# Last layers in chunks of 512 tokens, started inside the last attention frame

**Profiler page.** One profiled execution on the slowest core, in us unless ns is written; L12 is line 12 of the kernel. 1 busy time (PEld: TensorE's weight loads), 2 busy tenths in 40 slices (PEclk: granted clock), 3 DMA queues, 4 the chain that ended last, 5 costly groups with the idle time before them and its releaser, 6 DMA issues.

```text
span 1793.0 us, 28055 instructions
## 1 busy us (share of the span) xinstructions
PE 1598.6 (89%) x10499; PEld 636.6 (36%) x10499; DVE 1341.1 (75%) x2027; ACT 1274.5 (71%) x2062; POOL 960.1 (54%) x658
## 2 busy tenths in 40 slices
PE   5999999999999999999999999975777999999853
PEld 2444333433343333333343334324621222222212
DVE  5777777777777777777777777769589888888418
ACT  4877787778778777877787877854253877777841
POOL 2898777777777777777777777840000001111110
PEclk9999999999999999999999999997686999999976
DMA  4100011011111110101010110000010000000000
GB/s 122 23 22 21 24 35 24 20 27 32 25 22 26 27 30 21 24 22 38 21 24 24 32 24 20 23 8 1 1 42 1 14 14 14 14 14 14 14 14 24
DMA packets 50433, 42.34 MB, mean 24 GB/s; under 512 B 26021, under 2 KB 39242, under 8 KB 50298
## 3 DMA queue, kind: packets, MB, share of 16 engines
q1 hardware_dynamic: 50298, 40.55, 9.4%
HBM read 20.27 MB, written 1.31 MB: 12 GB/s over the span
## 4 chain that ended last, share of the span: by engine, by line
PE 55%; DVE 21%; issue 14%; ACT 7%; POOL 1%; DMA 1%; SPq 0%; ACTq 0%; POOLq 0%; DVEq 0%
PE PS L1420 14%; PE PS L1396 12%; PE PS L1408 11%; DVE nmx L1011 8%; PE PS L1742 4%; PE PS L1444 4%; ACT ering L734 3%; DVE mxp L1286 2%; PE PS L1463 2%; PE PS L1709 2%; DVE on L1041 2%; DVE yT L1053 2%; PE PS L1726 2%; PE PS L1684 1%; ACT ering L910 1%
## 5 line engine op out<-in xcount | busy, mean ns | idle before, releaser
L1011 DVE TENSOR_REDUCE nmx<-PS 128x1 f32<-128x1024 f32 x512 | 625.6, 1222 | 248.8 <-PE PS L1397 248.4
L557 POOL TENSOR_TENSOR ering<-ering 128x1024 f32<-128x1024 f32 x256 | 603.5, 2357 | 21.4
L734 ACT ACTIVATE ering<-PS,nmx 128x1024 f32<-128x1024 f32 x512 | 571.3, 1116 | 40.7 <-DVE nmx L1011 40.4
L1396 PE MATMUL PS<-region 64*128 64x512 f16 x1536 | 420.3, 381 | 18.1 <-ACT ering L734 13.7
L555 POOL TENSOR_SCALAR ering<-ering,rho 128x1024 f32<-128x1024 f32 x256 | 286.5, 1119 | 252.6 <-DVE rho L1020 251.7
L1397 PE MATMUL PS<-region 64*128 64x512 f16 x1536 | 420.3, 381 | 0.0
L1408 PE MATMUL PS<-ident,ering 128*128 128x128 f32 x2048 | 334.5, 286 | 15.6 <-ACT t L745 7.4
L1286 DVE TENSOR_REDUCE mxp<-PS 128x2 f32<-128x1024 f32 x256 | 303.4, 1219 | 45.5 <-PE PS L1726 39.7
L1408 PEld LDWEIGHTS PS<-ident,ering 128*128 128x128 f32 x2048 | 217.6, 141 | 295.2 <-issue 98.4
L910 ACT ACTIVATE ering<-PS 128x1024 f32<-128x1024 f32 x256 | 258.3, 1024 | 89.6 <-PE PS L1709 82.3
L1396 PEld LDWEIGHTS PS<-region 64*128 64x128 f16 x1536 | 104.9, 94 | 286.8 <-ACT ering L734 171.7
(11 more groups left out here) (287 smaller groups left out, 1863.5 us busy)
## 6 DMA issues: line engine op xcount, KB each, us to landing
region<-region SPq DMA_DIRECT2D x64, 256.0 KB, 3.6
osb<-scr SPq DMA_DIRECT2D x32, 128.0 KB, 3.3
rcp<-scr SPq DMA_DIRECT2D x32, 128.0 KB, 3.3
rcp<-scr SPq DMA_DIRECT2D x64, 64.0 KB, 2.0
x<-in_L_attn_X SPq DMA_DIRECT2D x4, 256.0 KB, 3.3
wq_raw<-in_L_attn_Wq SPq DMA_DIRECT2D x16, 64.0 KB, 3.2
wk_s<-in_L_attn_Wk SPq DMA_DIRECT2D x16, 64.0 KB, 1.9
wo_s<-in_L_attn_Wo SPq DMA_DIRECT2D x32, 32.0 KB, 2.6
```

What stands on the lines that cost most here:

```text
L557: P.tensor_tensor(e1, e1, e2, ALU.subtract).then_inc(s_sub_ok, 1)
L734: A.activation((E1, E2)[p][s % 4], PS[:, bank:bank + 2, :].rearrange("p a b -> p (a b)"), ACT.Exp, bias=nmx[:, 2 * s + p:2 * s + p + 1], s ...
L1011: V.tensor_reduce(nmx[:, 2 * s + p:2 * s + p + 1], PS[:, bank:bank + 2, :].rearrange("p a b -> p (a b)"), AX.X, ALU.max, negate=True).then ...
L1396: MM(PS[:, bank, :], top[0:64, ql, q], KT[b][0:64, p, kl, :], start=(j == 0), stop=(j == 2))
```

**Starting point.**

| what | value |
|---|---|
| time, median of 3 (lowest to highest) | 1793.45 us (1793.15 to 1796.05) |
| profiled execution: time; span | 1794.79 us; 1793.0 us |
| busy share of PE, DVE, ACT, POOL | 89%, 75%, 71%, 54% |
| first and last score matmul of the last frame (L1709) | 1680.22 and 1722.29 us |
| last round trip and projection: sums copied out (L884) to `yT` added (L674) | 1724.96 to 1739.54 us |
| first transpose of the last layers to the end | 1739.6 to 1793.0 us |
| 1640 to 1680 us: PE, DVE, ACT busy of 40.00 us; granted clock | 36.80, 34.42, 31.01; 1.00 |
| 1700 to 1716 us: PE, DVE, ACT busy of 16.00 us; granted clock | 12.71, 0.25, 11.76; 0.89 |
| 1730 to 1745 us: the same, of 15.00 us | 5.72, 1.68, 1.88; 0.50 |
| 1776 to 1793 us: the same, of 17.00 us | 0.00, 14.00, 0.00; 0.60 |

**Reference program.**

```python
def _L1_attn_ref(x, ...):                       # 16 heads of 8
    scores = jnp.einsum('bthd,bshd->bhts', q, k) * scale
    attn = jax.nn.softmax(scores, axis=-1)
    out = jnp.einsum('bhts,bshd->bthd', attn, v).reshape(B, T, C)
    return out @ wo_w.T + wo_b

def _L1_ffn_ref(x, W_r, W_k, W_v, mu_r, mu_k):
    x_prev = jnp.concatenate([jnp.zeros((B, 1, C), x.dtype), x[:, :-1, :]], axis=1)
    xr = mu_r * x + (1.0 - mu_r) * x_prev
    xk = mu_k * x + (1.0 - mu_k) * x_prev
    r = jax.nn.sigmoid(jnp.einsum('btc,dc->btd', xr, W_r))
    k_act = jnp.square(jax.nn.relu(jnp.einsum('btc,dc->btd', xk, W_k)))
    return r * jnp.einsum('btc,dc->btd', k_act, W_v)

x = x + _L1_attn_ref(_layernorm(x), ...)
x = x + _L1_ffn_ref(_layernorm(x), ...)
```

**Patch.** Chunk j is 512 tokens: 0 and 1 are batch 0, 2 and 3 batch 1. Each stage of the last layers is done by chunk. Chunk 0 and the beginning of chunk 1 run on VectorE and TensorE inside the last frame (steps 2 to 28), the rest of chunk 1 and chunk 2 up to its second transpose beside the last round trip, and chunk 3 behind it. In the last frame scores use two PSUM pairs in place of three, and two other banks hold the small results. The norm's root comes from VectorE steps (`inverse`, eleven small instructions) and not from ScalarE. PSUM is read by VectorE for the mix and the square; ScalarE applies Sigmoid itself, so that the addition of 1 and the reciprocal are gone; GpSimd adds x for chunks 0 to 2. In all frames ScalarE's copy of the sums (`copy_out1`) moves ahead of the exponential of its step, a small transpose (`spread1`) moves from step 4 to step 3, and the output projection of a half frame is made in two halves of 256 columns, in two steps.

```diff
+        def score_pair(n, t):
+
+            return 2 * (t % 2) if n == last1 - 1 else turns1(64 * (n + 1) + 2 * t + 1)
+
+        BZ, BX, BK, BR, BO4 = (4, 4, 0, 6), (5, 5, 1, 2), (4, 4, 0, 6), (2, 3, 1, 2), (4, 5, 0, 3)
...
+            for j in range(3):
+                pool.wait_ge(s_om_ok, j + 1)
+                at = slice(4 * j, 4 * j + 4)
+                P.tensor_tensor(t3[:, at, :], t3[:, at, :], x[:, at, :], ALU.add).then_inc(s_o_ok, 1)
 
...
+            def open_r(j):
+                act.wait_ge(s_r_mm, j + 1)
+                A.activation(t1[:, 4 * j:4 * j + 4, :].rearrange("p a b -> p (a b)"), PS[:, BR[j], :],
+                             ACT.Sigmoid).then_inc(s_r_ev, 1)
+
             for n in range(-1, last1 + 1):
                 for t in range(32):
+                    if t == 3 and n >= 1:
+                        copy_out1(2 * n - 1)
+                    if t == 19 and 0 <= n < last1:
+                        copy_out1(2 * n)
                     if 0 <= n < last1:
                         c = 32 * n + t
                         act.wait_ge(s_scores1, c + 1)
                         if c >= 8:
                             act.wait_ge(s_pv1, 15 * ((c - 8) // 16) + 2 * ((c - 8) % 16 // 2) + 1)
-                        at = turns1(64 * (n + 1) + 2 * t + 1)
+                        at = score_pair(n, t)
                         A.activation(ering[:, c % 8, :, :], PS[:, at:at + 2, :], ACT.Exp,
                                      scale=SCALE1).then_inc(s_exps1, 1)
-                    if t == 3 and n >= 1:
-                        copy_out1(2 * n - 1)
-                    if t == 4 and 0 <= n < last1:
+                    if t == 3 and 0 <= n < last1:
                         ct_copy1(2 * n + 1)
-                    if t == 19 and 0 <= n < last1:
-                        copy_out1(2 * n)
                     if t == 19 and n + 1 < last1:
                         ct_copy1(2 * (n + 1))
+                    if t == 15 and n == last1:
+                        open_r(0)
+                        open_r(1)
                     if t == 15 and n >= 1:
                         copy_y1(2 * n - 1)
                     if t == 31 and 0 <= n < last1:
                         copy_y1(2 * n)
-            root()
-            for i in range(4):
-                act.wait_ge(s_x4t_mm, i + 1)
-                A.activation(xT[:, 512 * i:512 * i + 512], PS[:, 4 + i, :], ACT.Copy).then_inc(s_x4t_ev, 1)
-            for i in range(4):
-
-                act.wait_ge(s_k_mm, i + 1)
-                A.activation(yT[:, 512 * i:512 * i + 512], PS[:, i, :], ACT.Relu).then_inc(s_k_ev, 1)
-            for i in range(4):
-                act.wait_ge(s_r_mm, i + 1)
-                A.activation(t1[:, 4 * i:4 * i + 4, :].rearrange("p a b -> p (a b)"), PS[:, 4 + i, :], ACT.Exp,
-                             scale=-1.0).then_inc(s_r_ev, 1)
+            open_r(2)
+            open_r(3)
...
+            def norm4(j):
+
+                at = slice(4 * j, 4 * j + 4)
+                dve.wait_ge(s_z1t_mm, j + 1)
+                link(V.tensor_tensor(x[:, at, :], x[:, at, :], PS[:, BZ[j], :].rearrange("p (i c) -> p i c", c=128),
+                                     ALU.add))
+                moments(lambda i: x[:, i, :], 4 * j, 4 * j + 4)
+                for i in range(4 * j, 4 * j + 4):
+                    ins = V.tensor_scalar(t1[:, i, :], x[:, i, :], mv[:, i, 0:1], rstd[:, i:i + 1], ALU.subtract,
+                                          ALU.mult)
+                ins.then_inc(s_x4_ok, 1)
+
+            def mix(j):
+
+                lo, hi = HF * j, HF * j + HF
+                dve.wait_ge(s_x4t_mm, j + 1)
+                if j == 0:
+                    dve.wait_ge(s_stv_ok, last1)
+                link(V.tensor_copy(xT[:, lo:hi], PS[:, BX[j], :]))
+                first = lo + (1 if j % 2 == 0 else 0)
+                for mu, om, dst, done in ((MUK, OMK, flat(t3), s_xk_ok), (MUR, OMR, flat(va), s_xr_ok)):
+                    link(V.tensor_scalar(dst[:, lo:hi], xT[:, lo:hi], cols[:, mu:mu + 1], None, ALU.mult))
+                    V.scalar_tensor_tensor(out=dst[:, first:hi], in0=xT[:, first - 1:hi - 1], scalar=cols[:, om:om + 1],
+                                           in1=dst[:, first:hi], op0=ALU.mult, op1=ALU.add).then_inc(done, 1)
+
+            def square(j):
+                at = slice(HF * j, HF * j + HF)
+                dve.wait_ge(s_k_mm, j + 1)
+                link(V.tensor_scalar(yT[:, at], PS[:, BK[j], :], 0.0, None, ALU.max))
+                V.tensor_tensor(yT[:, at], yT[:, at], yT[:, at], ALU.mult).then_inc(s_k2_ok, 1)
+
+            def open_o(j):
+                at = slice(4 * j, 4 * j + 4)
+                dve.wait_ge(s_r_ev, j + 1)
+                dve.wait_ge(s_o_mm, j + 1)
+                ins = V.tensor_tensor(t3[:, at, :], t1[:, at, :], PS[:, BO4[j], :].rearrange("p (i c) -> p i c", c=128),
+                                      ALU.mult)
+                if j < 3:
+                    ins.then_inc(s_om_ok, 1)
+                    return
+                link(ins)
+                V.tensor_tensor(t3[:, at, :], t3[:, at, :], x[:, at, :], ALU.add).then_inc(s_o3_ok, 1)
+
             for n in range(-1, last1 + 1):
                 for t in range(32):
                     qh, v = divmod(t, 16)
@@ -1291,44 +1348,28 @@
                         row_max1(2 * (n + 1))
                     if t == 7 and n >= 1:
                         invert1(2 * n - 1)
+                    if t == 7 and n == last1 - 1:
+                        norm4(0)
+                        mix(0)
+                        square(0)
+                        norm4(1)
                     if t == 23 and 0 <= n < last1:
                         invert1(2 * n)
-
-
-            dve.wait_ge(s_z1t_mm, 4)
-            link(V.tensor_tensor(x[:, :, :], x[:, :, :], PS[:, 0:4, :].rearrange("p a (i c) -> p (a i) c", c=128),
-                                 ALU.add))
-            stats(lambda i: x[:, i, :])
-            for i in range(TT):
-                V.tensor_scalar(t1[:, i, :], x[:, i, :], mv[:, i, 0:1], rstd[:, i:i + 1], ALU.subtract,
-                                ALU.mult).then_inc(s_x4_ok, 1)
-            link(V.tensor_scalar(cols[:, OMR:OMR + 1], cols[:, MUR:MUR + 1], -1.0, 1.0, ALU.mult, ALU.add))
-            link(V.tensor_scalar(cols[:, OMK:OMK + 1], cols[:, MUK:MUK + 1], -1.0, 1.0, ALU.mult, ALU.add))
-            dve.wait_ge(s_x4t_ev, 4)
-            t2f, t3f, vaf = flat(t2), flat(t3), flat(va)
-            for mu, om, dst in ((MUK, OMK, t3f), (MUR, OMR, vaf)):
-
-                link(V.tensor_scalar(dst, xT[:, :], cols[:, mu:mu + 1], None, ALU.mult))
-                for b in range(2):
-                    ins = V.scalar_tensor_tensor(
-                        out=dst[:, b * T + 1:b * T + T], in0=xT[:, b * T:b * T + T - 1], scalar=cols[:, om:om + 1],
-                        in1=dst[:, b * T + 1:b * T + T], op0=ALU.mult, op1=ALU.add)
-                ins.then_inc(s_xr_ok, 1)
-            for i in range(4):
-                dve.wait_ge(s_k_ev, i + 1)
-                at = slice(512 * i, 512 * i + 512)
-                V.tensor_tensor(yT[:, at], yT[:, at], yT[:, at], ALU.mult).then_inc(s_k2_ok, 1)
-
-            for i in range(4):
-                dve.wait_ge(s_r_ev, i + 1)
-                q = t1[:, 4 * i:4 * i + 4, :].rearrange("p a b -> p (a b)")
-                link(V.tensor_scalar(q, q, 1.0, None, ALU.add))
-                link(V.reciprocal(q, q))
-                dve.wait_ge(s_o_mm, i + 1)
-                link(V.tensor_tensor(t2f[:, 512 * i:512 * i + 512], PS[:, i, :], q, ALU.mult))
-                V.tensor_tensor(t3f[:, 512 * i:512 * i + 512], t2f[:, 512 * i:512 * i + 512],
-                                x[:, 4 * i:4 * i + 4, :].rearrange("p a b -> p (a b)"),
-                                ALU.add).then_inc(s_o_ok, 1)
+                    if t == 23 and n == last1 - 1:
+                        mix(1)
+                        square(1)
+
+
+            norm4(2)
+            mix(2)
+            square(2)
+            norm4(3)
+            open_o(0)
+            mix(3)
+            open_o(1)
+            square(3)
+            open_o(2)
+            open_o(3)
...
                 c = 32 * n + t
                 if n + 1 < last1 or t < 1:
                     pe.wait_ge(s_maxed1, 32 * (n + 1) + t)
+                    if n == last1 - 1:
+                        pe.wait_ge(s_exps1, c - 2)
                 else:
-                    pe.wait_ge(s_exps1, c - 2)
-                at = turns1(64 * (n + 1) + 2 * t + 1)
+                    pe.wait_ge(s_exps1, c - 1)
+                at = score_pair(n, t)
...
-            def to_out1(hf):
+            def to_out1(hf, part):
                 pe.wait_ge(s_on1_ok, hf + 1)
-                MM(MISC, wo1[:, hf // 4, :], on[:, :], start=True, stop=True).then_inc(s_y1_mm, 1)
+                at = slice(256 * part, 256 * part + 256)
```

(111 more changed lines are left out.)

**Predicted.** It took a serial chain behind the last frame and, in full frames, VectorE's maxima with 45.5 us idle before them as the bounds. 1793.5 - 35.5 (end) - 16 (frames) + 1 (last frame) = 1743 us, range 1730 to 1760.

**Outcome.** Change in run time: -2.6%.

The kernel after takes 1746.76 us (median of four runs, 1743.37 to 1752.5), where before took 1794.75 us in the same comparison: ratio 0.9736, 95% interval 0.9704 to 0.9768. The medians are 48.0 us apart. The profiled execution took 1749.5 us with a span of 1747.5 us, so the two profiled spans differ by 45.5 us. The kernel after's executions do not agree closely: those at 1743.37 and 1744.03 us had a granted clock of 0.966 over the whole span, those at 1749.5 and 1752.5 us one of 0.961 and 0.960, and the profiled one is among the latter.

The account below looks back on a forecast made before the run.

Parts of the forecast that it names:

- The end: Behind the last frame: only chunk 3 remains behind yT, 17.5 to 18 us in place of 53.5, so 35.5 us saved.
- the frames: Full frames: earlier copy of the sums and split projection save 1.1 us in each of 14 half frames, or 16 us.
- the last frame: Last frame: less stall at two copies against inserted TensorE work and one bank pair less, plus 1 us net.
- The copy ahead of the exponential: Full frames, copy of the sums: removes most of 1.61 us idle in each of 14 half frames, leaving about 0.4.
- The split of the output projection: Full frames: the output projection in two halves gives 0.1 or 0.2 us more in each half frame.
- The earlier copies: Last frame: two copies of the sums stall about 3.5 us less.
- The inserted work: Last frame: five inserted blocks of TensorE work, 0.9 us each, delay exponentials that have one bank pair less.
- way to the other side: Inserted transposes wait for norms, postponing both round trips; full steps pay 0.2 us, 224 times: about 1800 us; slower given 0.02.

**Why the prediction was right, and where its terms were off.**

The forecast was 1743 us (1730 to 1760), 50.5 us less than the 1793.45 us known then. Measured were 1746.76 us, 46.7 us less than that and 48.0 less than the 1794.75 us of the kernel before in the same comparison. The mechanism held: the last layers moved out of the serial end of the kernel, and the frames lost part of their stalls. All three terms of the sum came out less good than forecast. The end was to be 35.5 us shorter, the frames 16 us shorter and the last frame 1 us longer; 32.6, 11.8 and 1.8 us came, which makes 42.6 us. The other 2.9 us between the profiled spans lie before the first copy of the sums, where executions of the same code differ by more. So the total came nearer to the forecast than its terms did, and that much of it is luck.

**The main cause is the end of the kernel.** The stretch from the last copy of the sums to the end shrank from 68.04 to 35.47 us, 32.6 of the 45.5 us between the two profiled spans. With the last layers by chunks alone and the three small moves in the frames taken back (copy of the sums ahead of the exponential, small transpose a step earlier, output projection in two halves), the kernel took 1763.73 us, ratio 0.9825, and this stretch 34.29 us. Within the stretch, Sigmoid in place of Exp, addition of 1 and reciprocal is worth 13.4 us on the kernel before (54.67 in place of 68.04 us) and 14.4 us in the chunked kernel (49.84 against 35.47 us with the reciprocals put back). So 18 to 19 us are left for all the rest of the chunks: the work moved beside the last frame and the round trip, the norm's root on VectorE, the copies that VectorE took from ScalarE, and GpSimd's additions. That is a difference and not a run of its own, and these were not separated.

**The end was forecast 35.5 us shorter, it was 32.6.** This is the term that was mis-sized. The prediction took chunk 2's norm and mix as hidden beside the last round trip, with 17.5 to 18 us behind the last addition into `yT`. In the trace that addition ends at 1727.48 us, 15.5 us behind the last copy of the sums in place of 14.6, and 20.0 us follow. The norm of chunk 2 starts only at 1716.35 us, since VectorE's queue has the reciprocal of the sums ahead of it, and only 11.1 us are left from there to the end of the addition. Chunk 2's work on VectorE up to its square took 13.0 us, 1.9 us past that end: 9.3 us of it by the durations of the other chunks, 2.0 us for two places where it was slowed by GpSimd (below), 1.2 us of waiting for its transpose, and small gaps. Chunk 2 held the other path too: its transpose stood in TensorE's queue ahead of the last output projection, so ScalarE's copy came 3.00 us behind the end of GpSimd's product in place of 2.17. With the last transpose of `yT` put ahead of chunk 2's r projection in TensorE's order, the stretch was 35.02 us, only 0.45 less, because VectorE was still busy with chunk 2. In the kernel with the chunks alone, where nothing on VectorE was slowed, it was 34.29 us. Putting the norm of chunk 2 ahead of the reciprocal was not tried; VectorE stood 1.71 us there.

**The frames were forecast 16 us shorter, 11.8 can be laid to the change.** The prediction's own working does not give 16: 1.61 us less 0.4, and 0.1 or 0.2 for the split projection, are 1.3 to 1.4 us and not 1.1, and 14 times 1.1 are 15.4. The half frame went from 22.18 to 21.23 us, 0.95, or 0.8 without the one long stall of the kernel before. The copy ahead of the exponential took the idle time at the copy from 1.61 to 0.47 us as forecast, but every other copy had only 1.39 to lose (it became 0.52). The split of the output projection, forecast to gain 0.1 or 0.2 us, gained nothing that the trace shows: 0.51 us twice in place of 0.94 once. With the three moves alone the kernel took 1778.09 us, ratio 0.9904, or 17 us: 11.6 us from the first copy to the last maximum and 4.3 in the last frame. The three were not run one by one.

**The last frame was forecast 1 us longer, it was 1.8.** The earlier copies gave 4.3 us where 3.5 were forecast. The inserted work took 6.05 us (46.98 against 40.93 us with the moves alone) where 4.5 were forecast. The step that failed there is that the inserted transposes would cost only their own time: the one at step 10 waited 2.80 us for VectorE's norm, ScalarE stood 3.32 us, and TensorE's clock fell behind it. The prediction had this only as its way to the other side. In the two kernels without this wait the inserted work cost less: 3.3 us where the chunks stood without the small moves, and 2.4 us (43.29 us) with this transpose moved to step 14. The second shows in the trace only; the medians, 1746.29 and 1746.76 us, do not resolve a difference.

**The way to the other side did not come.** The prediction feared that both round trips would be postponed and each full step would cost 0.2 us more. The second of the three reciprocals of the sums, which stands behind the norm of chunk 1, came 4.77 us behind its copy of the sums (1695.13 to 1699.90 us) in place of 4.28 (1707.09 to 1711.37), which is 0.5 us, and the full steps kept their pace: between two stalls VectorE took seven maxima in 8.40 us in both kernels.

**What to carry to other kernels.**

When work is hidden beside a round trip, add up the whole chain of the hidden work from the instruction that it really has to follow in its engine's queue, not its busy time. Here chunk 2's 9.3 us on VectorE looked small against the 15.5 us from the copy to the addition, but it could start only 11.1 us ahead of the end and still set the end. An instruction put into the in-order queue of the engine that feeds all others should be placed where its input is surely there: here a wait cost its own 2.80 us and a lower clock behind it. A copy that frees a buffer for another engine belongs ahead of the copying engine's own next long instruction, as the idle time of 1.61 us that became 0.47 shows here.

**What the runs showed of the hardware.**

**Some VectorE instructions that meet a GpSimd instruction wait it out, and are shown as busy for longer.** The timeline of the kernel after, beside the round trip:

```profile
1720.52 2.10 DVE L1299 TENSOR_SCALAR t<-x,mv,rstd 128x128 f32<-128x128 f32 x4
1721.28 1.26 POOL L665 TENSOR_TENSOR on<-osb,rcp 128x512 f32<-128x512 f32 x1 [8.61 <-DMA rcp<-scr]
...
1726.21 1.27 POOL L684 TENSOR_TENSOR yT<-yT,yc 128x512 f32<-128x512 f32 x1 [3.67 <-ACT yc L914]
1726.26 1.76 DVE L1313 SCALAR_TENSOR_TENSOR va<-xT,cols,va 128x511 f32<-128x511 f32 x1
```

The same four normalisations took 1.11 or 1.12 us for the other three chunks, the same mix 0.75 us. The kernel with the chunks alone had GpSimd's product start at 1737.28 us, when the four (1736.42 us, 1.11 us) were nearly done; nothing was slowed on VectorE, GpSimd's product took 1.38 us in place of 1.26, and its last stage was the shortest, 34.29 us. Not every instruction is slowed. A copy out of PSUM (L1309, 1736.26 us) beside GpSimd's addition at 1735.73 us kept its 0.69 us, and with the reciprocals back in the chunks one of them, at 1759.24 us from SBUF to SBUF, kept its 3.35 us beside a GpSimd addition that ran from 1758.94 to 1760.32 us. The Trainium skill, page "SBUF — State Buffer", section "SBUF: two separate sides", states that VectorE and GpSimd share a pair of ports as "an exclusive lock, not a bandwidth split", taken for a whole instruction by whichever starts first, where the VectorE instruction is in a two-port mode, or has two SBUF inputs and GpSimd's instruction reads SBUF. The trace agrees: the mix, with two SBUF inputs, began 0.05 us behind GpSimd's addition and ended 0.54 us behind its end, and the four normalisations ended 0.08 us behind GpSimd's product.

**A short wait of TensorE in the middle of dense work is followed by a lower clock.** In the last frame TensorE waited 2.80 us at the inserted transpose, and the granted clock was 0.76 in the mean of the next 7 us; within them it was 0.50 from 1684 to 1686 us and 1.00 again from 1688 us. With the last transpose of `yT` put ahead of a projection, near the kernel's end, the wait was 2.85 us and the mean 0.76 again. With the reciprocals put back it was 4.20 us, and the mean 0.51, near the lower of the two levels, 1.2 GHz. With this transpose moved four steps later there was no such wait, and the clock stayed at 1.00, which is 2.4 GHz. These are four executions, one each.
